# A message-passing layer on 3,125 nodes: first edge layer four quads at once, flushes and loads moved, a fifth quad from the input

### What is the reference?

```python
h = relu(layernorm(x))                        # per node
s = h @ W_sc * node_attr                      # self connection, per irrep
y = h @ W_l1 * node_attr                      # the table that edges gather from
w = silu(edge_attr_10 @ W_fc1 / sqrt(10)) @ W_fc2 / sqrt(100)   # 10 -> 100 -> 128, per edge
w1, w2, w3, w4 = split(w, 4)
y0, y1 = y[src][:, :32], y[src][:, 32:]       # gathered rows
mid = concat(w1*y0*ea0, w4*dot(y1, ea1)/sqrt(3), (w2*y0) x ea1, w3*y1*ea0)
agg = segment_sum(mid, dst)                   # 3,125 nodes
out = x + sin(pi/8)*s + cos(pi/8) * (agg @ W_l2) * node_attr / 4
```

### Which lines change?

- `fc1` runs for the four quads of a group one after the other (four row tiles of 32 rows), twice a turn: after the products of the fourth quad, ahead of its sums, and at the turn's end. Before, it ran for two quads at a time, four times a turn. ScalarE's SiLU and TensorE's `fc2` are ordered to match: at the first quad of a group nothing is ahead, and `fc2` runs for two quads there.
- The two flushes of a turn are staged at the second and fifth quad instead of the fourth and sixth.
- The first lengths and `fc1` weights are loaded behind the table's stores.
- Five quads instead of four take their rows from the input; the filling matmuls before the loop go from four to two a time.
- The self connection is staged, mapped and added apart from the sums; after the loop its matmuls have banks of their own and its staging comes ahead of that of the sums.

```diff
@@ -47,12 +47,12 @@
 QUADS = -(-EDGES // QE)
 BODY = 8
 SLOTS = 8
-EARLY = 4
+EARLY = 5
 TURNS = QUADS // BODY
 TILES = QUADS * TQ
 LEAD = 3
 SLOTS_C = CHUNKS + LEAD
-FLUSH_AT = (3, 5)
+FLUSH_AT = (1, 4)
 PAIRS = SLOTS_C // 2
 FIRST_PAIR = LEAD // 2
 WIN = 42
@@ -68,7 +68,7 @@
 HOT_MAX = max(b - a for a, b in zip(HOT_CUTS, HOT_CUTS[1:]))
 WARM = 12
 WARM_END = 1
-FILL = 4
+FILL = 2
 ROUND_UP = 0.51
 
 assert GROUP * BASIS_ROWS == P and BODY == 2 * GROUP and BASIS <= BASIS_ROWS
@@ -191,6 +191,7 @@
         win_ps = pb("win_ps")
         flush_ps = pb("flush_ps")
         last_ps = [flush_ps, edge_ps[2]]
+        self_ps = [win_ps, agg_ps[0]]
         rows_ps = win_ps[:, 0:FEAT]
         iota_ps = [a[:, NK * WIN:(NK + 1) * WIN] for a in agg_ps]
         xt_ps, y_ps = edge_ps[0:2], edge_ps[2:4] + agg_ps
@@ -313,14 +316,14 @@
             sp.dma_start(dq_sb[:, :], dst_quads).then_inc(s_dq, 16)
             sp.dma_start(dst_sb[:, :], dst_tiles).then_inc(s_dst, 16)
             sp.dma_start(src_sb[:, :], src_rows[:, 0:P]).then_inc(s_src, 16)
+            sp.dma_start(ea_sb[:, TILES:, :], edge_at[:, TILES:, :]).then_inc(s_ea_first, 16)
+
+            for g, (c, n) in enumerate(GROUPS):
+                sp.wait_ge(s_ysb, g + 1)
+                sp.dma_start(y_rows[:, c:c + n, :], y_sb[:, c:c + n, :]).then_inc(s_table, 16)
             sp.dma_start(fc1_sb[:, :], fc1_w).then_inc(s_fc, 16)
             for half in range(2):
                 load_lengths(half, 0)
-            sp.dma_start(ea_sb[:, TILES:, :], edge_at[:, TILES:, :]).then_inc(s_ea_first, 16)
-
-            for g, (c, n) in enumerate(GROUPS):
-                sp.wait_ge(s_ysb, g + 1)
-                sp.dma_start(y_rows[:, c:c + n, :], y_sb[:, c:c + n, :]).then_inc(s_table, 16)
             sp.wait_ge(s_table, 16 * len(GROUPS))
             sp.dma_start(ea_sb[:, 0:TILES, :], edge_at[:, 0:TILES, :]).then_inc(s_ea, 16)
 
@@ -479,10 +482,9 @@
                         act.wait_ge(y_free, step + BODY + AHEAD + 1 - EARLY)
                         stage(bass.ds((b * BODY + j + AHEAD) * TQ, TQ), (j + AHEAD) % SLOTS)
 
-                        if j % 2 == 0:
-                            act.wait_ge(fc1_done, step + 4)
-                        act.wait_ge(fc2_done, step + 2)
-                        silu(j + 2)
+                        if j % GROUP < GROUP - 2:
+                            act.wait_ge(fc2_done, step + 2)
+                            silu(j + 2)
 
                         turn = r * TURNS + b
                         if j < HOTS - 1:
@@ -493,6 +495,12 @@
                             act.wait_ge(s_src, turn * 16 + 32)
                             act.sem_inc(hot_begun, 1)
                             one_hot(0, turn * HOTS + HOTS)
+
+                        if j % GROUP == GROUP - 1:
+                            act.wait_ge(fc1_done, step + 1 + GROUP)
+                            act.wait_ge(fc2_done, step + 2)
+                            silu(j + 1)
+                            silu(j + 2)
 
         @block.vector
         def _(dve):
@@ -618,6 +626,7 @@
             last.then_inc(s_wscaled, 1)
 
             statistics(nb + 3)
+            statistics(nb + 4)
             variances(CHUNKS, EARLY * TQ)
 
             def build_sel(col, i, places, part=range(TQ)):
@@ -678,12 +687,17 @@
                 return nc.vector.value_load(base_row[0:1, bass.ds(quad, 1)],
                                             min_val=0, max_val=SLOTS_C * P - WIN)
 
-            def stage(c, half, n, adds):
+            def stage_self(c, half, n):
 
                 dve.wait_ge(mapped, n)
+                dve.sem_inc(waits_met, 1)
+                nc.vector.tensor_copy(h_stage[:, half, :],
+                                      h_all[:, bass.ds(c, 1), :].rearrange("p o f -> p (o f)")).then_inc(self_staged, 1)
+
+            def stage_sums(c, half, n, adds):
+
                 dve.wait_ge(summed, adds)
                 dve.sem_inc(waits_met, 1)
-                nc.vector.tensor_copy(h_stage[:, half, :], h_all[:, bass.ds(c, 1), :].rearrange("p o f -> p (o f)"))
                 nc.vector.tensor_copy(stage_sb[:, :, half, :],
                                       agg[:, :, bass.ds(c * P, P)]).then_inc(staged, 1)
 
@@ -694,19 +708,26 @@
                 nc.vector.tensor_copy(agg[:, :, bass.ds(c * P, P)],
                                       blank[:, :, :].to_broadcast([P, NK, P])).then_inc(cleared, 1)
 
-            def to_output(c, ps, n, turn):
+            def rows_of(c):
+                return out_sb[:, bass.ds(c, 1), :].rearrange("p o f -> p (o f)")
+
+            def skip(c, ps, n, turn):
+
+                dve.wait_ge(self_mapped, n)
+                dve.wait_ge(s_out, turn * 16 + 16)
+                nc.vector.scalar_tensor_tensor(
+                    rows_of(c), ps, self_scale[:, bass.ds(c, 1)], rows_of(c),
+                    ALU.mult, ALU.add).then_inc(skipped, 1)
+
+            def to_output(c, ps, n):
                 dve.wait_ge(mapped, n + 2)
                 dve.wait_ge(flushed, n + 1)
-                dve.wait_ge(s_out, turn * 16 + 16)
-                rows = out_sb[:, bass.ds(c, 1), :].rearrange("p o f -> p (o f)")
-                nc.vector.scalar_tensor_tensor(
-                    rows, ps[:, P:2 * P], self_scale[:, bass.ds(c, 1)], rows,
-                    ALU.mult, ALU.add).then_inc(skipped, 1)
                 dve.wait_ge(skipped, n)
                 nc.vector.scalar_tensor_tensor(
-                    rows, ps[:, 0:P], attr_all[:, bass.ds(c, 1)], rows,
+                    rows_of(c), ps[:, 0:P], attr_all[:, bass.ds(c, 1)], rows_of(c),
                     ALU.mult, ALU.add).then_inc(flushed, 1)
 
+            dve.sem_inc(s_once, 1)
             dve.sem_inc(mapped, 2)
             dve.sem_inc(flushed, 2)
             dve.wait_ge(s_blank, 5)
@@ -720,6 +741,8 @@
                 nc.vector.tensor_scalar(base_row[:, 1:], base_row[:, 1:], float(WIN), float(SLOTS_C * P - WIN),
                                         ALU.add, ALU.min).then_inc(moved, 1)
                 dve.wait_ge(moved, r * 3 + 3)
+                dve.wait_ge(s_once, r + 1)
+                dve.sem_inc(waits_met, 1)
                 dve.sem_inc(waits_met, 1)
                 with nc.vector.Fori(0, TURNS) as b:
                     turn = r * TURNS + b
@@ -787,21 +810,29 @@
                         for k, at in enumerate(FLUSH_AT):
                             n = turn * 2 + k + 1
                             if j == at:
-                                stage(b * 2 + k, k, n, step + 2)
+                                stage_self(b * 2 + k, k, n)
+                                stage_sums(b * 2 + k, k, n, step + 2)
                                 clear(b * 2 + k, n)
                             if j == at + 2:
-                                to_output(b * 2 + k, flush_ps, n, turn)
+                                dve.wait_ge(mapped, n + 2)
+                                skip(b * 2 + k, flush_ps[:, P:2 * P], n, turn)
+                                to_output(b * 2 + k, flush_ps, n)
                 nc.vector.memset(self_scale[:, 0:2 * TURNS], 0.0).then_inc(s_once, 1)
-                dve.wait_ge(s_once, r + 1)
             add_sums(last_base, (QUADS - 1) % 2, rounds * QUADS)
+            dve.wait_ge(s_once, rounds + 1)
+            dve.sem_inc(waits_met, 1)
 
             with nc.vector.Fori(0, PAIRS - first) as k:
                 n = (rounds * TURNS + k) * 2 + 1
                 c = last_pairs(first + k) * 2
                 for half in range(2):
-                    stage(c + half, half, n + half, rounds * QUADS + 2)
+                    stage_self(c + half, half, n + half)
                 for half in range(2):
-                    to_output(c + half, last_ps[half], n + half, rounds * TURNS)
+                    stage_sums(c + half, half, n + half, rounds * QUADS + 2)
+                for half in range(2):
+                    skip(c + half, self_ps[half][:, 0:P], n + half, rounds * TURNS)
+                for half in range(2):
+                    to_output(c + half, last_ps[half], n + half)
 
         @block.tensor
         def _(pe):
@@ -831,7 +862,9 @@
 
                 c, n = COL_GROUPS[g]
                 pe.wait_ge(s_ht, g + 1)
-                if g >= 4:
+                if g - 4 >= len(GROUPS):
+                    pe.wait_ge(s_early, g - 3 - len(GROUPS))
+                elif g >= 4:
                     pe.wait_ge(s_ysb, g - 3)
                 for k in range(n):
                     last = nc.tensor.matmul(y_ps[g % 4][:, k * P:(k + 1) * P],
@@ -891,21 +924,22 @@
             pe.wait_ge(s_fc, 16)
             pe.wait_ge(s_len[0], 16)
             pe.wait_ge(s_ht, ng)
-            pe.wait_ge(s_early, EARLY - 1)
-            fc1(0, 0)
-            fc1(0, 1)
+            pe.wait_ge(s_early, 3)
+            fc1(0)
             pe.wait_ge(s_wscaled, 2)
             pe.wait_ge(s_blank, 4)
             pe.wait_ge(s_early, EARLY)
-            pe.wait_ge(silu_done, 1)
-            fc2(0)
-
```

(49 more changed lines are left out.)

### What does the profiler show before the change?

One profiled execution on the slowest core, in us unless ns is written; L12 is line 12 of the kernel. 1 busy time (PEld: TensorE's weight loads), 2 busy tenths in 40 slices (PEclk: granted clock), 3 DMA queues, 4 the chain that ended last, 5 costly groups with the idle time before them and its releaser, 6 DMA issues.

```text
span 525.1 us, 13511 instructions
## 1 busy us (share of the span) xinstructions
PE 499.0 (95%) x3865; PEld 442.7 (84%) x3865; DVE 381.5 (73%) x1204; ACT 249.7 (48%) x693; POOL 384.7 (73%) x409
## 2 busy tenths in 40 slices
PE   7999999999999999999998999999998899999897
PEld 6888888989888889898887888898788788988785
DVE  8968868777688687767677676777577666876675
ACT  8856264445362644453624523635435424526331
POOL 7667777777777777777777777777777777777770
PEclk9999999999999999999999969999999969999999
DMA  9842232232222322322332222332223132223130
GB/s 245 227 127 57 77 83 54 73 85 77 63 71 80 80 55 75 84 76 54 81 80 77 57 76 55 80 80 80 55 75 85 50 80 70 65 75 85 50 80 25
DMA packets 30462, 42.03 MB, mean 80 GB/s; under 512 B 7773, under 2 KB 20061, under 8 KB 30453
## 3 DMA queue, kind: packets, MB, share of 16 engines
q0 software_dynamic: 12896, 26.44, 19.6%
q1 hardware_dynamic: 17557, 15.48, 10.2%
HBM read 38.42 MB, written 3.47 MB: 80 GB/s over the span
## 4 chain that ended last, share of the span: by engine, by line
POOL 38%; PE 28%; issue 16%; DVE 9%; DVEq 3%; DMA 2%; POOLq 1%; ACT 1%; ACTq 0%
POOL y_src L376 38%; PE agg_ps L948 6%; PE agg_ps L944 6%; PE edge_ps L882 5%; PE win_ps L925 4%; PE edge_ps L877 3%; DMA y_src<-y_table,idx_now 2%; DVEq L678 2%; DVE sel L626 1%; PE flush_ps L860 1%; DVE stats L514 1%; DVE agg L290 1%; DVE xn L543 1%; ACT hot L431 1%; PE flush_ps L915 1%
## 5 line engine op out<-in xcount | busy, mean ns | idle before, releaser
L376 POOL DMA_INDIRECT y_src<-y_table,idx_now x387 | 366.2, 946 | 121.9 <-issue 115.5
L460 ACT ACTIVATE h_sb<-edge_ps 128x512 f32<-128x512 f32 x106 | 63.0, 595 | 164.4 <-PE edge_ps L877 160.0
L626 DVE SCALAR_TENSOR_TENSOR sel<-agg_ps,dst_rel,ea_sb 128x168 f32<-128x168 f32 x416 | 136.6, 386 | 2.3
L882 PE MATMUL edge_ps<-c_sb,h_sb 128*128 128x128 f32 x840 | 114.8, 280 | 0.9 <-ACT h_sb L460 0.9
L882 PEld LDWEIGHTS edge_ps<-c_sb,h_sb 128*128 128x128 f32 x840 | 103.9, 195 | 11.5 <-issue 11.5
L944 PE MATMUL agg_ps<-sel,prod 128*128 128x42 f32 x728 | 93.8, 280 | 17.0 <-DVE prod L743 16.3
L944 PEld LDWEIGHTS agg_ps<-sel,prod 128*128 128x128 f32 x728 | 90.1, 195 | 22.1 <-issue 21.7
L740 DVE TENSOR_TENSOR prod<-edge_ps,y_src 128x256 f32<-128x256 f32 x91 | 38.4, 422 | 94.5 <-DMA y_src<-y_table,idx_now 50.0
L925 PEld LDWEIGHTS win_ps<-xn,hot 128*128 128x128 f32 x650 | 80.3, 195 | 30.2 <-issue 30.2
L948 PE MATMUL agg_ps<-sel,prod 128*128 128x126 f32 x728 | 105.2, 288 | 0.0
L431 ACT ACTIVATE hot<-src_sb,c_sb 128x128 f32<-128x128 int32 x330 | 104.1, 390 | 0.0
(11 more groups left out here) (108 smaller groups left out, 344.7 us busy)
## 6 DMA issues: line engine op xcount, KB each, us to landing
len_sb<-lengths_dram SPq DMA_DIRECT2D x28, 256.0 KB
y_src<-y_table,idx_now POOLq DMA_INDIRECT x387
out_dram<-out_sb SPq DMA_DIRECT2D x13, 128.0 KB
y_table<-xn SPq DMA_DIRECT2D x6, 256.0 KB, 4.1
src_sb<-src_rows_dram SPq DMA_DIRECT2D x14, 64.0 KB
out_sb<-x_dram SPq DMA_DIRECT2D x1, 832.0 KB, 7.9
ea_sb<-edge_at_dram SPq DMA_DIRECT2D x1, 832.0 KB, 5.1
out_sb<-x_dram SPq DMA_DIRECT2D x1, 512.0 KB, 5.0
```

Of the source, the lines that this page charges most:

```text
L376: pool.indirect_dma_start(y_src[:, slot, t, 0:FEAT], None, y_table[:, :], bass.IndirectOffsetOnAxis(idx_now[:, slot, t:t + 1], 0),).then_i ...
L460: nc.scalar.activation(h_sb[:, j % 2, :], edge_ps[j % GROUP][:, :], ACT.Silu, scale=C_FC1).then_inc(silu_done, 1)
L626: last = nc.vector.scalar_tensor_tensor(sel[:, i, t, :, :], places.unsqueeze(1).to_broadcast([P, NK, WIN]), dst_rel[:, bass.ds(col + t, 1) ...
L882: last = nc.tensor.matmul(edge_ps[j % GROUP][:, t * P:(t + 1) * P], h_sb[:, j % 2, t * P:(t + 1) * P], fc2_sb[:, :], start=True, stop=True)
```

### What were the times without the change?

| | before |
|---|---|
| median of 3 runs (range) | 527.83 us (527.48 to 528.48) |
| profiled execution, its own time | 526.89 us |
| its span in the profile | 525.1 us |
| TensorE (PE) busy | 499.0 us, 95% |
| GpSimd (POOL) busy | 384.7 us, 73% |
| VectorE (DVE) busy | 381.5 us, 73% |
| ScalarE (ACT) busy | 249.7 us, 48% |
| mean granted TensorE clock | 0.975 |
| 387 gathers from the table (L376) | 366.2 us busy, 946 ns each; 121.9 us idle before them, 115.5 us of it "issue" |
| chain that ended last, by engine | POOL 38%, PE 28%, issue 16%, DVE 9% |

### Did it help?

About level: a run takes 0.48% more time than it did.

| | before | changed |
|---|---|---|
| median of 7 runs (range) | 527.69 us (527.25 to 528.48) | 530.39 us (529.59 to 531.52) |
| ratio to before, 95% interval | | 1.0048 (1.0029 to 1.0068) |
| profiled execution, its own time | 526.89 us | 531.27 us |
| its span | 525.1 us | 529.4 us |
| TensorE busy | 499.0 us | 491.3 us |

The account below looks back on a forecast made before the run. The prediction took GpSimd's stream of gathers to bound the kernel. It summed 4.0 us from the start and 1.2 us from the self connection to 5.2 us saved, forecasting 522.6 us, range 520.0 to 525.0 us.

Parts of the forecast that it names:

- GpSimd's stream of gathers bounds the kernel, not TensorE: Whole kernel: 387 gathers from the table, 1.26 us each almost without a wait, set the time, though TensorE is busiest.
- Two pairs of first layers fewer are 2.1 us a turn: TensorE in the loop: 27.6 us less over 13 turns, counted as nearly none because it mostly turns into waits.
- Four gathers move ahead of the wait for the table: GpSimd at the start: the 4.30 us wait shrinks to the usual 0.30 us, so the stream ends 4.0 us sooner.
- a shortage of slots: Early quads: they finish later since the fifth lands later; if GpSimd runs out of slots, up to 2 us lost.
- Moving the second flush's output is about even: Behind the last gather: the second flush's output moves from the eighth quad to the seventh, about even.
- Taking the self connection off the last flush saves 1.2 us: After the loop: its matmul, addition and copies leave the chain, in all about 1.2 us.
- The strongest way to end slower, a bubble at each group's start: Loop: `fc2`, products and sums in series exceed saving and slack, say 1.5 us at each of 26 groups; about 562 us.

### Why was the prediction wrong?

**The main cause.** The fifth quad's rows landed 5.0 us behind their last gather, at 33.8 us, because 832 KB of edge attributes were being loaded at that time. The loop started 6.9 us later than before (first products at 46.07 instead of 39.22 us), GpSimd, which had indices for only eight gathers from the table until the loop began, stopped for 5.6 us, and GpSimd's gathers are what times this kernel. With that one load held back until the rows were there, the rows landed at 30.4 us, the wait fell to 2.2 us, and the time fell from 530.39 to 527.48 us (ratio to the kernel before from 1.0048 to 1.0001, the intervals apart). So 3.4 us of the wait belong to the load. The other 1.9 us over the usual gap belong to the fifth quad itself: even on time its rows land 3.1 us later than the fourth's did before, and GpSimd reaches its stop about 4 us sooner (38.9 us against 43.1 us, from where on it needs the loop to run). In the profile with the load held back the last gather ended 1.9 us sooner than before (510.0 against 511.9 us), not 4.0 us. The Trainium skill, "DMA: Bandwidth & Descriptors", section "Queues, rings and completion order", says that each DMA engine serves by turns, a packet at a time, the queues that have work for it; that the gathers finished together with a load from another queue agrees with this, though no run here shows the turns themselves.

**The second cause.** Behind the last gather the kernel took 15.9 us instead of 13.2 us. With the flushes at the second and fifth quad, the output of the second flush stands on VectorE between the seventh quad's work and the eighth quad's products, and TensorE has no flush left to do meanwhile: it idled 1.24 and 0.59 us within the last quad, its granted clock fell to the lower level, and four first layers and a warming matmul took 2.09 and 2.07 us, ahead of the last flush, instead of about 1.07 us each. In all four profiles with the flushes moved the clock fell within the last 14 us, in none of the four with the old places before the last outputs were added. But it fell in the loop as well, seven or eight times from 60 to 500 us against two to five times. With the flushes alone put back the kernel took 529.31 us (1.0024, interval 1.0005 to 1.0043, which overlaps the change's); with the load held back in both, putting them back took the time from 527.48 to 525.47 us (1.0001 to 0.9945, intervals apart; by the ratios 3.0 us, by the medians, on two chips, 2.0 us). So that the moved flushes cost time is shown; the way is not. That the idle time makes the clock fall is inferred from their order in the traces; no run idled TensorE and changed nothing else.

Point by point:

- *GpSimd's stream of gathers bounds the kernel, not TensorE.* Right, and it decides everything else. In the kernel before with the grouped first layer alone, TensorE worked 19 us less over 410 us of the loop, the gathers kept their pace, and the time was 527.57 us against 527.12 us for the kernel before beside it (1.0011, interval 0.9996 to 1.0026).
- *Two pairs of first layers fewer are 2.1 us a turn, and hardly any of it comes through.* Right in both: four took 1.07 us in the loop. The Trainium skill, "TensorE: Matmul & The Clock Gate", section "Measured speedup vs the span model", has 3.07 times the speed for four row tiles of that size. The trace has two and four tiles at the same 1.06 to 1.07 us, so doubling the tiles came free; no run here has one alone to hold against the 3.07.
- *Four gathers move ahead of the wait for the table, and the stream ends 4.0 us sooner.* This is the step that failed. Its first half held: the wait of 4.30 us is gone. But it looked at when the fifth quad is gathered (28.7 us) and not at when it lands and what hangs on it: the loop's start, and with it the eighth quad's indices and the first free slot. The prediction named a shortage of slots there, left it out of the sum and put up to 2 us on it as a risk; the new wait was 5.3 us over the usual gap, more than the 4.0 us gained, and the stream ended 1.6 us later than before.
- *The early quads alone.* With four early quads and the rest of the change the gathers wait at the start as before, the loop starts at 39.3 us, and the kernel took 528.93 us (1.0013, interval 0.9987 to 1.0040): so a fifth quad that comes as late as this shows no gain. Whether it costs anything isn't settled by this pair, for the interval overlaps the change's (1.0029 to 1.0068).
- *Moving the second flush's output is about even.* Wrong: on VectorE it was a swap, but both flushes put back were worth about 3.0 us with the load held back in both kernels. The sum left out what TensorE did in that wait and what its clock was over the last flush; that the clock hung on the wait is inferred.
- *Taking the self connection off the last flush saves 1.2 us.* Mis-sized. With the flushes in their old places, from the last sums' addition to the end of the last output took 4.4 us (517.93 to 522.33 us) against 4.85 us before (517.82 to 522.67 us), 0.45 us less: both copies of its rows now stand between that addition and the staging of the sums, 0.6 us on the same engine. In the changed kernel, at the lower clock, it took 7.1 us.
- *The strongest way to end slower, a bubble at each group's start.* In the changed kernel's profile it didn't happen: VectorE waited long there, up to 6.9 us, and no gather after 60 us waited longer than 0.3 us. It was near, though: in the profile of the changed kernel without the warming matmul, one group started at the lower clock, VectorE waited 7.5 us, and two gathers waited 0.7 and 1.7 us. The kernel got slower by the way that the prediction had priced at no more than 2 us, together with one that it had called even.

What stays open: how the cost splits between the causes to better than about 1 us, for the intervals reach about 0.002 to either side; and what moves single executions of the kernel with the flushes alone put back between 526.55 and 530.99 us. In three profiles of kernels with the load not held back, the fifth quad landed at 33.8, 33.2 and 32.3 us and GpSimd waited 5.6, 5.0 and 4.3 us for the loop to start, so part of that spread may be the landing time.

### What carries over to other kernels?

Where a stream of gathers sets the pace, work taken from the busiest engine is worth nothing (19 us here), and what starts or starves the stream is worth all: ask of each item moved ahead of a wait when its data lands, who waits for it, and for how long the stream has indices and slots until then. Taking one item ahead of a wait also takes one from the stock that carries the stream to the next (here twelve gathers became eight). A load that goes out in the same microseconds on another queue can delay it, and may not be needed yet; here one more wait in front of it gave back 0.5% of the time. Before moving a small job away, look at which engine it kept busy: near the end, TensorE may need that work between its waits to keep its clock just where its speed counts (inferred here, not shown).

### What did the runs show of the hardware?

- The last indirect gather of the fifth quad landed 1.6 us behind the end of its instruction with the DMA engines at a busy share of 0.28 (28 to 31 us, the load held back), and 5.0 us behind it at 0.89, with an 832 KB load issued 2.2 us before that end; the load itself took 7.0 us to land instead of 5.1 us.
- Four 32x512 float32 first layers in four row tiles took as long as two, 1.07 against 1.06 us, at the higher clock, and 2.02 us at the lower (519.72 to 521.74 us).
- The lower clock, met more often in the change (mean 0.954 against 0.975), delayed no gather in the loop of its profile. With the grouped first layer alone the mean was 0.955 to 0.972 in ten executions, against 0.976 to 0.999 in those of the kernel before, and the ratio of the times 1.0011 (0.9996 to 1.0026). Where the stream was short of stock, in one turn of the kernel without the warming matmul, two gathers waited 0.7 and 1.7 us behind a stretch at the lower clock.
- Behind the last gather it cost more: four first layers and the warming matmul took 3.9 us ahead of the last flush (519.72 to 523.61 us), and 2.1 us at the higher clock (516.94 to 519.07 us, with the flushes put back).
